# Softplus behind the weights' splitting in a last stage, and two output tiles in a stage of heads

## The chip, the cores and the metric

The program runs on one Trainium2 chip, on all 8 of its cores at once. Each core computes 4 of the 32 batch elements and no core exchanges data with another. The time of a run is that of its slowest core, in device microseconds. A core has five engines with a queue of instructions each: TensorE (PE, matrix products), VectorE (DVE), ScalarE (ACT), GpSimd (POOL) and SyncE (SP), which here issues all DMA transfers. An engine works its queue strictly in order and waits at semaphores for the others.

## The reference, cut to what matters

Two layers, each an attention block and a feed-forward block with a residual sum, on x of shape (32, 128, 1024). The change lies in the second layer's attention and in its feed-forward block:

```python
def _L1_xattn_ref(query, key, value, Wq, Wk, Wv, Wo):       # 32 heads of 32 columns, 8 of keys and values
    q = (query @ Wq)...; k = (key @ Wk)...; v = (value @ Wv)...
    probs = jax.nn.softmax(jnp.einsum('bhqd,bhkd->bhqk', q, k) * scale, axis=-1)
    out = jnp.einsum('bhqk,bhkd->bhqd', probs, v)
    return out @ Wo                                         # 1024 x 1024
def _L1_ffn_ref(x, sign, scale):
    s = jax.nn.softplus(scale)                              # scale is one number
    return jnp.einsum('bsi,io->bso', x, sign) * s           # sign is 1024 x 1024, of +1 and -1
x = x + _L1_xattn_ref(_layernorm(x), ctx_4096, ctx_4096, ...)
x = x + _L1_ffn_ref(_layernorm(x), L1_ffn_sign, L1_ffn_scale)
```

## The kernel before, in words

The program is three blocks of hand-ordered queues, one after the other: layer 0's attention; the heads (layer 0's feed-forward block and layer 1's attention heads, `layer0_ffn_layer1_heads`); and the last stage (`layer1_out_and_ffn`: the product with Wo, the residual sum, a layer norm, the product with sign). At a block's end all engines meet, and the next block's instructions begin when the last has arrived. Nothing is scheduled by a program: the order of each engine's queue is the order of the code.

Products are made in a split form. A matrix of fp32 numbers is rounded to a high part (ScalarE, a copy into the rounded type) and the rest becomes a low part (a subtraction, by VectorE or GpSimd); `product` (line 87, matmuls at lines 89 to 91) then issues three matmuls for each pair of tiles: high by high, high by low, low by high. Wo and sign are each 8 tiles of 128 x 1024. Their raw numbers are loaded in the heads (line 1069, eight transfers of 1 MB in all), but they are split in the last stage: high parts by ScalarE at line 1887, low parts by VectorE at line 1930, the 8 tiles of Wo first, then the 8 of sign.

The heads. For each batch element the 8 groups of heads are scored, made probabilities and transposed, and the outputs gather in one PSUM bank, 4 groups at a time. ScalarE copies the bank to SBUF twice per batch element (`copy_out`, line 1432), into halves 0 and 1 of the tile `b_o`, and SP stores the tile to DRAM (line 1076, to `o_scratch`). There is one such tile, so the copies of a batch element first wait for the store of the one before (line 1431). Between the two copies of the last batch element stand, on ScalarE, one exponential and four copies of transposed probabilities (line 1427), and on TensorE three groups of four transposes (line 1245) and the product with the values (line 1259).

The last stage. SP loads the scale (line 1769), then o and x2 for the first two batch elements (lines 1774 and 1776). ScalarE's queue begins with the softplus of the scale, `ln(1 + exp(-|scale|))`, an Exp and a Ln on one column (lines 1880 and 1882), which waits for two small instructions of VectorE on the loaded scale (lines 1922 and 1924). Then it rounds the first o (`split_o`, line 1877), the 8 tiles of Wo, the second o, and the 8 tiles of sign. GpSimd makes o's low part (line 1803). TensorE's first product, o of the first batch element by Wo (tile `c_o_wide`), waits for o's low part once and then, in its first half of columns, for each low tile of Wo in turn: 8 tiles, three matmuls each, and a second half of 24 matmuls after it. VectorE adds x2 to it at line 1912 (`add_o`), which in its queue stands behind the 8 low tiles of Wo and the first 5 of sign; the other 3 follow. `add_o` releases GpSimd's layer norm (lines 1809 to 1815), ScalarE's normalized rows (line 1897), their transposes (line 1855) and the next product with Wo, which takes the same PSUM tile. The four batch elements then follow one another, and VectorE's last instruction for each (line 1947) makes y, which SP stores.

Of the kernel before, what the change touches and what calls it, by code (L numbers as in the profile page):

```python
# [39 lines left out]
KVD = KV1 * D1  # L40
UQ = UH + BOT
MASKED = 1e30
GELU_C = 0.7978845608028654
GELU_A = 0.044715

# [838 lines left out]
def layer0_ffn_layer1_heads(nc, sems, w, ffn_weights, wide_weights, next_raw, next_loaded, keep, rows, x1_dram, kv_dram, x2_dram, o_dram):  # L884
# [6 lines left out]
    with ExitStack() as ctx:  # L891
        def sb(name, shape, dt=F32):
            return ctx.enter_context(nc.sbuf_tensor(f"b_{name}", shape, dt))
# [62 lines left out]
        s_inv = [sb(f"s_inv{r}", [P, REP]) for r in range(2)]  # L956
        prob = sb("prob", [P, 4, GCOL])
        probT = [sb(f"probT{r}", [P, GCOL]) for r in range(4)]
        o_sb = sb("o", [P, 2, HALF])

        s_load = sem("loaded")
        s_raw = [sem(f"raw_loaded{n}") for n in range(KT)]
# [75 lines left out]
        def _(sp):  # L1038
# [24 lines left out]
            def turn(eng, before, i, qk, ffn, first):  # L1063
                if i is not None and i.index == OWN - 1:

                    need(sp, q_ready, i, 2)
                    for name, tile, loaded in zip(("L1_xattn_Wo", "L1_ffn_sign"), next_raw, next_loaded):
                        for n in range(0, KT, 2):
                            sp.dma_start(tile[:, n:n + 2], w[name][:, n:n + 2]).then_inc(loaded, 16)
                if first is not None:  # L1070
                    load_x1(first)
                if before is not None:
                    if qk is not None:
                        load_kv(qk)
                    need(sp, o_copied, before, 2)
                    sp.dma_start(o_dram[before.index], o_sb[:, :, :].rearrange("p a b -> p (a b)")).then_inc(o_out.sems[before.odd], 16)
                if ffn is not None:
                    need(sp, x2_made, ffn, 1)
                    sp.dma_start(x2_dram[ffn.index], x2[ffn.odd][:, :]).then_inc(x2_out.sems[ffn.odd], 16)
# [231 lines left out]
        def _(act):  # L1311
# [116 lines left out]

            def copy_out(i, n):
                need(act, o_ready, i, n + 1)  # L1430
                need(act, o_out, i.before(1), 1)
                nc.scalar.copy(o_sb[:, n], out_bank[:, :]).then_inc(o_copied.sem, 1)

            def start(eng, i):
                make_h(i)
# [266 lines left out]
def layer1_out_and_ffn(nc, sems, w, wide_weights, weights_raw, weights_loaded, x2_dram, o_dram, out, y_out):  # L1702

    with ExitStack() as ctx:
# [168 lines left out]
        def _(act):  # L1873
# [2 lines left out]
                need(act, o_ready, i.before(2), 1)  # L1876
                nc.scalar.copy(o_hl[i.odd][0][:, :, :].rearrange("p t c -> p (t c)"), o_in_sb[i.odd][:, :]).then_inc(o_high.sem, 1)

            act.wait_ge(s_soft_dve, 2)
            nc.scalar.activation(soft[:, 2:3], soft[:, 1:2], ACT.Exp, scale=-1.0).then_inc(s_soft_act, 1)  # L1880
            act.wait_ge(s_soft_act, 1)
            nc.scalar.activation(soft[:, 3:4], soft[:, 2:3], ACT.Ln, bias=1.0).then_inc(s_soft_act, 1)  # L1882
            split_o(Batch(0))
            for loaded, raw, (high, low) in zip(weights_loaded, weights_raw, (wo, sign)):
                act.wait_ge(loaded, 16 * KT // 2)
                for n in range(KT):
                    nc.scalar.copy(high[:, n], raw[:, n]).then_inc(s_high, 1)
                if high is wo[0]:
                    split_o(Batch(1))

            def fill(eng, i):
                pass
# [14 lines left out]
        def _(dve):  # L1907
# [10 lines left out]
                nc.vector.memset(carrier[:, :], 0.0)  # L1918
                nc.vector.bn_aggr(ln_mv[:, :], ln_stats[:, :, :]).then_inc(ln_step.sem, 1)

            dve.wait_ge(s_scale, 16)
            nc.vector.tensor_scalar(soft[:, 4:5], soft[:, 0:1], -1.0, None, ALU.mult).then_inc(s_soft_dve, 1)
            dve.wait_ge(s_soft_dve, 1)
            nc.vector.tensor_tensor(soft[:, 1:2], soft[:, 0:1], soft[:, 4:5], ALU.max).then_inc(s_soft_dve, 1)
            dve.wait_ge(s_soft_act, 2)
            nc.vector.tensor_scalar(soft[:, 4:5], soft[:, 0:1], 0.0, soft[:, 3:4], ALU.max, ALU.add).then_inc(s_soft_dve, 1)
            for n in range(2 * KT):
                dve.wait_ge(s_high, n + 1)
                high, low = (m[:, n % KT] for m in (wo if n < KT else sign))
                nc.vector.tensor_tensor(low, weights_raw[n // KT][:, n % KT], high.bitcast(F32), ALU.subtract).then_inc(s_low, 1)  # L1930
                if n == 2 * KT - 4:
                    add_o(Batch(0))
            dve.wait_ge(s_soft_dve, 3)
            dve.wait_ge(s_low, 2 * KT)

# [122 lines left out]
```

## Time and profile before

| | |
|---|---|
| median of the runs shown | 1404.36 us (1401.78 to 1589.52, 3 runs) |
| profiled execution: its own time | 1401.48 us |
| its longest span, core 4 | 1399.7 us (the cores: 1388.8 to 1399.7) |
| PE / DVE / ACT / POOL busy, share of the span | 92% / 82% / 67% / 71% |
| last stage on core 4 | from 1283.55 us to the end |

The profile is one execution of the program; times count from the core's first instruction. "Busy" is the share of the span in which an engine executed something. A time in brackets behind a row of a timeline is how long the engine stood idle before it, and after the arrow stands what released it. The spans of the 8 cores differ by up to 11 us, so the slowest core can be another one after a change.

### The profile page before, as it was taken

To read this page: it belongs to the slowest core of one execution; us is meant where nothing else is said; L and a number is where in the kernel's file an instruction comes from. 1 tells how busy PE (TensorE), PEld (TensorE's weight loads), DVE (VectorE), ACT (ScalarE), POOL (GpSimd) and SP (SyncE) were. 2 spreads that over 40 slices of the span, in tenths; PEclk is the share of its full clock that TensorE was granted. 3 is DMA by queue.
4 is the path that set the end of the run, shared out by engine and by line. 5 is a ranking of instruction groups with operands and counts; after the bars stand their busy time and mean duration, and the time that the engine had idled before them with its cause. 6 is when DMAs were issued, how large, how long until landed. Compare 5 with 4: busy or idle time off the path is not lost. (4 is left out here: it accounts for less than half of the span.)

```text
span 1399.7 us, 19396 instructions; the slowest of 8 cores (1388.8 to 1399.7 us)
## 1 busy us (share of the span) xinstructions
PE 1284.0 (92%) x6442; PEld 957.8 (68%) x6442; DVE 1153.0 (82%) x1573; ACT 942.0 (67%) x1561; POOL 990.5 (71%) x771
## 2 busy tenths in 40 slices
PE   4899999999999999999999999999895588983898
PEld 2577777777777777777777777777674466651686
DVE  4899999999999999999999999999732678983612
ACT  4587787878878878787787878877642446654410
POOL 2589999899999999999999899998852213232210
PEclk9999999999999999999999999999996699996999
DMA  4766566655545565555455555547514201054020
GB/s 128 143 142 145 151 144 129 128 113 126 130 106 106 125 129 124 106 137 120 106 111 130 128 115 121 136 91 174 101 53 134 85 30 37 25 179 181 0 75 30
DMA packets 166183, 156.57 MB, mean 112 GB/s; under 512 B 11842, under 2 KB 145796, under 8 KB 164804
## 3 DMA queue, kind: packets, MB, share of 16 engines
q1 hardware_dynamic: 166084, 155.33, 46.6%
q8 instruction: 52, 0.85, 0.3%
q14 instruction: 47, 0.39, 0.1%
HBM read 78.74 MB, written 9.44 MB: 63 GB/s over the span
## 5 line engine op out<-in xcount | busy, mean ns | idle before, releaser
L435 POOL TENSOR_TENSOR a_q_T_lo<-a_q_T_raw,a_q_T_hi 128x512 fp32r<-128x512 f32 x256 | 328.9, 1285 | 60.9 <-ACT a_q_T_raw L675 60.9
L507 PE MATMUL a_qT_and_c<-a_k_expT,a_ctxT 128*128 128x512 f32 x512 | 266.8, 603 | 4.9 <-issue 4.2
L427 POOL TENSOR_TENSOR a_q_sm<-a_q_sm,a_q_inv 128x1024 f32<-128x1024 f32 x128 | 246.3, 1924 | 8.0 <-DVE a_q_inv L790 8.0
L674 ACT CAST a_q_T_hi<-a_qT_and_c 128x512 fp32r<-128x512 f32 x256 | 149.8, 585 | 99.1 <-PE a_qT_and_c L515 96.2
L660 ACT ACTIVATE a_k_exp<-a_k_bank,a_k_neg 128x1024 f32<-128x1024 f32 x126 | 141.2, 1121 | 46.7 <-DVE a_k_neg L766 46.6
L515 PEld LDWEIGHTS a_qT_and_c<-a_ident,a_q_sm 128*128 128x128 f32 x1024 | 125.6, 143 | 67.4 <-issue 59.0
L766 DVE TENSOR_REDUCE a_k_neg<-a_k_bank 128x1 f32<-128x1024 f32 x126 | 150.2, 1192 | 19.9 <-PE a_k_bank L91 19.9
L786 DVE TENSOR_REDUCE a_q_sum<-a_q_sm 128x16 f32<-128x1024 f32 x128 | 153.7, 1201 | 13.4 <-ACT a_q_sm L665 13.4
L780 DVE TENSOR_TENSOR a_q_sm<-a_q_wide,a_q_neg 128x1024 f32<-128x1024 f32 x128 | 156.7, 1224 | 4.4
L777 DVE TENSOR_REDUCE a_q_neg<-a_q_wide 128x16 f32<-128x1024 f32 x128 | 150.6, 1176 | 10.5 <-PE a_q_wide L91 10.5
L515 PE MATMUL a_qT_and_c<-a_ident,a_q_sm 128*128 128x128 f32 x1024 | 155.4, 274 | 2.0 <-ACT a_q_T_raw L675 2.0
L772 DVE STREAM_TRANSPOSE a_k_blocks<-a_k_exp 128x1024 f32<-128x1024 f32 x128 | 154.7, 1227 | 0.2
L89 PE MATMUL a_k_bank<-a_ctx_hi,a_wkT_hi 128*128 128x512 f32 x252 | 131.0, 520 | 24.1 <-ACT a_k_exp L660 13.1
L675 ACT COPY a_q_T_raw<-a_qT_and_c 128x512 f32<-128x512 f32 x256 | 152.5, 596 | 0.0
L665 ACT ACTIVATE a_q_sm<-a_q_sm 128x1024 f32<-128x1024 f32 x128 | 136.3, 1065 | 5.0 <-DVE a_q_sm L780 5.0
L89 PE MATMUL a_q_wide<-a_wqT_hi,a_xn_hl_hi 128*128 128x512 f32 x256 | 112.0, 438 | 0.7 <-DVE a_q_sm L780 0.7
L507 PEld LDWEIGHTS a_qT_and_c<-a_k_expT,a_ctxT 128*128 128x128 f32 x512 | 89.8, 191 | 24.3 <-issue 11.1
L90 PE MATMUL a_q_wide<-a_wqT_lo,a_xn_hl_hi 128*128 128x512 f32 x256 | 101.6, 397 | 0.0
L91 PE MATMUL a_q_wide<-a_wqT_hi,a_xn_hl_lo 128*128 128x512 f32 x256 | 101.3, 396 | 0.0
L91 PE MATMUL a_k_bank<-a_ctx_hi,a_wkT_lo 128*128 128x512 f32 x252 | 101.2, 402 | 0.0
L91 PE MATMUL a_o_bank<-a_q_T_hi,a_mix_hl_lo 128*128 128x512 f32 x256 | 100.7, 393 | 0.0
L90 PE MATMUL a_k_bank<-a_ctx_lo,a_wkT_hi 128*128 128x512 f32 x252 | 100.6, 399 | 0.0
(274 smaller groups left out, 2899.7 us busy)
## 6 DMA issues: line engine op xcount, KB each, us to landing
a_k_expT<-a_k_blocks SPq DMA_DIRECT2D x512, 128.0 KB, 3.2
a_ctx_raw<-in_ctx_dram SPq DMA_DIRECT2D x32, 512.0 KB, 7.7
a_x<-in_x_dram SPq DMA_DIRECT2D x32, 512.0 KB, 6.8
a_ctxT<-in_ctx_T_dram SPq DMA_DIRECT2D x32, 512.0 KB, 5.0
b_wq_raw<-in_L_xattn_Wq_dram SPq DMA_DIRECT2D x8, 512.0 KB, 11.4
wo_raw<-in_L_xattn_Wo_dram SPq DMA_DIRECT2D x4, 1024.0 KB, 11.2
sign_raw<-in_L_ffn_sign_dram SPq DMA_DIRECT2D x4, 1024.0 KB, 20.7
x_scratch<-a_o SPq DMA_DIRECT2D x4, 512.0 KB, 2.6
```

The source lines that it names most:

```text
L89: nc.tensor.matmul(out, lhs[0], rhs[0], start=first, stop=False)
L90: nc.tensor.matmul(out, lhs[0], rhs[1], start=False, stop=False)
L91: return nc.tensor.matmul(out, lhs[1], rhs[0], start=False, stop=last)
L427: nc.gpsimd.tensor_tensor(sm, sm, q_inv[n % 2][:, :].unsqueeze(2).to_broadcast([P, 2 * H0, D0]), ALU.mult).then_inc(q_normed, 1)
L435: nc.gpsimd.tensor_tensor(lo, raw, hi.bitcast(F32), ALU.subtract).then_inc(q_low, 1)
L507: nc.tensor.matmul(c_bank[:, :], ctxT[i % 2][:, m], k_expT[i % 2][:, m], start=(m == 0), stop=(m == KT - 1)).then_inc(c_step, 1)
L515: mm = nc.tensor.transpose(qT_bank[:, t * P:(t + 1) * P], q_sm[s // 2 % NPAIR][:, at:at + P], ident[:, :])
L675: nc.scalar.copy(raw, qT_bank[:, :]).then_inc(q_stored, 1)
L772: nc.vector.transpose(k_blocks[i % 2][:, :, t], k_exp[t % NKE][:, :].rearrange("p (b n) -> p b n", n=QUAD)).then_inc(k_turned, 1)
L777: nc.vector.tensor_reduce(q_neg[n % 2][:, :], qv, AX.X, ALU.max, negate=True).then_inc(q_maxed, 1)
L780: nc.vector.tensor_tensor(q_sm[n % NPAIR][:, :].rearrange("p (h d) -> p h d", d=D0), qv, q_neg[n % 2][:, :].unsqueeze(2).to_broadcast([P, ...
L786: nc.vector.tensor_reduce(q_sum[n % 2][:, :], q_sm[n % NPAIR][:, :].rearrange("p (h d) -> p h d", d=D0), AX.X, ALU.add).then_inc(q_summed, 1)
```

## The change

In the heads, `o_sb` becomes two tiles, used in turn: the copies of a batch element wait for the store of the one before the last instead of the last one. In the last stage, ScalarE rounds the first 4 tiles of Wo before it rounds the first o (`WO_FIRST`), then the other 4, the second o and the 8 tiles of sign, and the softplus comes behind all of these. On VectorE the two instructions that prepare the softplus stand behind the 8th low tile of Wo, and the third, which finishes it, behind the last low tile of sign. Nothing else is changed; no instruction is added or removed.

```diff
+WO_FIRST = 4
...
-        o_sb = sb("o", [P, 2, HALF])
+        o_sb = [sb(f"o_{p}", [P, 2, HALF]) for p in range(2)]
...
-                    sp.dma_start(o_dram[before.index], o_sb[:, :, :].rearrange("p a b -> p (a b)")).then_inc(o_out.sems[before.odd], 16)
+                    sp.dma_start(o_dram[before.index], o_sb[before.odd][:, :, :].rearrange("p a b -> p (a b)")).then_inc(o_out.sems[before.odd], 16)
...
                 need(act, o_ready, i, n + 1)
-                need(act, o_out, i.before(1), 1)
-                nc.scalar.copy(o_sb[:, n], out_bank[:, :]).then_inc(o_copied.sem, 1)
+                need(act, o_out, i.before(2), 1)
+                nc.scalar.copy(o_sb[i.odd][:, n], out_bank[:, :]).then_inc(o_copied.sem, 1)
...
-            act.wait_ge(s_soft_dve, 2)
-            nc.scalar.activation(soft[:, 2:3], soft[:, 1:2], ACT.Exp, scale=-1.0).then_inc(s_soft_act, 1)
-            act.wait_ge(s_soft_act, 1)
-            nc.scalar.activation(soft[:, 3:4], soft[:, 2:3], ACT.Ln, bias=1.0).then_inc(s_soft_act, 1)
-            split_o(Batch(0))
+            def softplus():
+                act.wait_ge(s_soft_dve, 2)
+                nc.scalar.activation(soft[:, 2:3], soft[:, 1:2], ACT.Exp, scale=-1.0).then_inc(s_soft_act, 1)
+                act.wait_ge(s_soft_act, 1)
+                nc.scalar.activation(soft[:, 3:4], soft[:, 2:3], ACT.Ln, bias=1.0).then_inc(s_soft_act, 1)
+
             for loaded, raw, (high, low) in zip(weights_loaded, weights_raw, (wo, sign)):
                 act.wait_ge(loaded, 16 * KT // 2)
                 for n in range(KT):
+                    if high is wo[0] and n == WO_FIRST:
+                        split_o(Batch(0))
                     nc.scalar.copy(high[:, n], raw[:, n]).then_inc(s_high, 1)
                 if high is wo[0]:
                     split_o(Batch(1))
+            softplus()
...
-            dve.wait_ge(s_scale, 16)
-            nc.vector.tensor_scalar(soft[:, 4:5], soft[:, 0:1], -1.0, None, ALU.mult).then_inc(s_soft_dve, 1)
-            dve.wait_ge(s_soft_dve, 1)
-            nc.vector.tensor_tensor(soft[:, 1:2], soft[:, 0:1], soft[:, 4:5], ALU.max).then_inc(s_soft_dve, 1)
-            dve.wait_ge(s_soft_act, 2)
-            nc.vector.tensor_scalar(soft[:, 4:5], soft[:, 0:1], 0.0, soft[:, 3:4], ALU.max, ALU.add).then_inc(s_soft_dve, 1)
             for n in range(2 * KT):
...
                 if n == 2 * KT - 4:
                     add_o(Batch(0))
+                if n == KT - 1:
+                    dve.wait_ge(s_scale, 16)
+                    nc.vector.tensor_scalar(soft[:, 4:5], soft[:, 0:1], -1.0, None, ALU.mult).then_inc(s_soft_dve, 1)
+                    dve.wait_ge(s_soft_dve, 1)
+                    nc.vector.tensor_tensor(soft[:, 1:2], soft[:, 0:1], soft[:, 4:5], ALU.max).then_inc(s_soft_dve, 1)
+            dve.wait_ge(s_soft_act, 2)
+            nc.vector.tensor_scalar(soft[:, 4:5], soft[:, 0:1], 0.0, soft[:, 3:4], ALU.max, ALU.add).then_inc(s_soft_dve, 1)
```

The three places where this moves instructions. First, ScalarE's queue at the end of the heads, the last batch element, with the semaphores that each instruction waits for (`b_o_ready`: the bank is complete; `b_o_out_e` and `b_o_out_o`: the stores of the even and of the odd batch elements). Before:

```order
L1432 COPY b_o<-b_out 128x512 [waits b_o_out_e,b_o_ready]
L1419 ACTIVATE b_prob<-b_prob 128x512 [waits b_s_less]
L1427 COPY b_probT<-b_turn 128x512 [waits b_o_ready,b_p_turned]
L1427 COPY b_probT<-b_turn 128x512 [waits b_p_turned] x3
L1432 COPY b_o<-b_out 128x512 [waits b_o_out_e,b_o_ready]
```

And now:

```order
L1433 COPY b_o<-b_out 128x512 [waits b_o_out_o,b_o_ready]
L1420 ACTIVATE b_prob<-b_prob 128x512 [waits b_s_less]
L1428 COPY b_probT<-b_turn 128x512 [waits b_o_ready,b_p_turned]
L1428 COPY b_probT<-b_turn 128x512 [waits b_p_turned] x3
L1433 COPY b_o<-b_out 128x512 [waits b_o_out_o,b_o_ready]
```

The order is the same; the last batch element (number 3) waits for the store of number 1 where it waited for that of number 2. Second, ScalarE's queue as the last stage begins (`c_wo_hi` and `c_sign_hi` are the weights' high parts, `c_o_hl_hi` is o's, `c_soft` the softplus). Before:

```order
L1880 ACTIVATE c_soft<-c_soft 128x1
L1882 ACT_TABLE_LOAD
L1882 ACTIVATE c_soft<-c_soft 128x1
L1877 CAST c_o_hl_hi<-c_o 128x1024
L1887 CAST c_wo_hi<-wo_raw 128x1024 x8
L1877 CAST c_o_hl_hi<-c_o 128x1024
L1887 CAST c_sign_hi<-sign_raw 128x1024 x8
```

And now:

```order
L1891 CAST c_wo_hi<-wo_raw 128x1024 x4
L1878 CAST c_o_hl_hi<-c_o 128x1024
L1891 CAST c_wo_hi<-wo_raw 128x1024 x4
L1878 CAST c_o_hl_hi<-c_o 128x1024
L1891 CAST c_sign_hi<-sign_raw 128x1024 x8
L1882 ACTIVATE c_soft<-c_soft 128x1
L1884 ACT_TABLE_LOAD
```

Four of Wo's tiles moved ahead of o, and the softplus with its table load moved from the front to behind sign. Third, VectorE's queue in the same place (`wide_weights` are the low parts, `c_x_0` is the sum of `add_o`). Before:

```order
L1922 TENSOR_SCALAR c_soft<-c_soft 128x1
L1924 TENSOR_TENSOR c_soft<-c_soft 128x1
L1926 TENSOR_SCALAR c_soft<-c_soft 128x1
L1930 TENSOR_TENSOR wide_weights<-wo_raw,c_wo_hi 128x1024 x8
L1930 TENSOR_TENSOR wide_weights<-sign_raw,c_sign_hi 128x1024 x5
L1912 TENSOR_TENSOR c_x_0<-c_o_wide,c_x_0 128x1024
```

And now:

```order
L1929 TENSOR_TENSOR wide_weights<-wo_raw,c_wo_hi 128x1024 x8
L1934 TENSOR_SCALAR c_soft<-c_soft 128x1
L1936 TENSOR_TENSOR c_soft<-c_soft 128x1
L1929 TENSOR_TENSOR wide_weights<-sign_raw,c_sign_hi 128x1024 x5
L1917 TENSOR_TENSOR c_x_0<-c_o_wide,c_x_0 128x1024
```

The low tiles lead the queue, two of the small instructions stand in their middle, and the third (line 1938 now) stands behind the last three tiles of sign.

## Rows read from the trace of the kernel before

**Rows 1.** The view of all cores: span and granted TensorE clock of two cores.

```profile
core 4: 1399.7 us, clock 0.962
...
core 7: 1397.9 us, clock 0.967
```

**Rows 2.** Chain of waits, core 4, 1220 to 1400: start us, us, what.

```profile
1283.55 2.74 DMA c_soft<-in_L_ffn_scale_dram
1286.92 1.28 ACT L1882
...
1309.12 0.23 PE c_o_wide L90
...
1309.62 1.23 DVE c_x L1912
```

**Rows 3.** Timeline of ACT, core 4: start us, us, engine, line, op [idle before <-releaser].

```profile
1270.65 0.58 ACT L1432 COPY b_o<-b_out 128x512 f32<-128x512 f32 x1 [4.93 <-DMA o_scratch<-b_o]
...
1279.85 0.58 ACT L1432 COPY b_o<-b_out 128x512 f32<-128x512 f32 x1 [2.05 <-PE b_out L1259]
```

**Rows 4.** Timeline of PE, core 4, in the heads' last batch.

```profile
1265.89 1.06 PE L1259 MATMUL b_out<-b_probT,b_kv 128*32 128x512 f32 x8
1272.38 1.08 PE L1245 MATMUL b_turn<-b_ident,b_prob 128*128 128x128 f32 x4 [5.43 <-ACT b_probT L1427]
```

**Rows 5.** Timeline of ACT, core 1, the heads' last two output copies.

```profile
1262.63 0.59 ACT L1432 COPY b_o<-b_out 128x512 f32<-128x512 f32 x1 [1.30 <-PE b_out L1259]
...
1270.46 0.59 ACT L1432 COPY b_o<-b_out 128x512 f32<-128x512 f32 x1 [2.05 <-PE b_out L1259]
```

**Rows 6.** Timeline of ACT, core 7, the same two copies.

```profile
1268.23 0.59 ACT L1432 COPY b_o<-b_out 128x512 f32<-128x512 f32 x1 [1.76 <-DMA o_scratch<-b_o]
...
1276.51 0.59 ACT L1432 COPY b_o<-b_out 128x512 f32<-128x512 f32 x1 [2.05 <-PE b_out L1259]
```

**Rows 7.** Timeline of all engines, core 4, as the heads' block begins.

```profile
1064.63 0.34 SPq L1043 DMA_DIRECT2D b_bu<-in_L_ffn_bu_dram  x1
...
1064.65 2.32 ACT L1312 CAST b_uq_high<-ffn_uq_raw 128x2560 fp32r<-128x2560 f32 x1 [2.56 <-PEq L153]
```

**Rows 8.** Timeline of ACT, core 4, last stage: o's high part, then Wo's.

```profile
1288.32 1.03 ACT L1877 CAST c_o_hl_hi<-c_o 128x1024 fp32r<-128x1024 f32 x1
1289.26 7.67 ACT L1887 CAST c_wo_hi<-wo_raw 128x1024 fp32r<-128x1024 f32 x8
...
1297.78 7.69 ACT L1887 CAST c_sign_hi<-sign_raw 128x1024 fp32r<-128x1024 f32 x8
```

**Rows 9.** DMA issues, core 4, o's first load: line, count, KB, us to landing.

```profile
c_o<-o_scratch SPq DMA_DIRECT2D x1, 512.0 KB, 4.2
```

**Rows 10.** Timeline of POOL, core 4, last stage: o's low parts.

```profile
1289.49 2.35 POOL L1803 TENSOR_TENSOR c_o_hl_lo<-c_o,c_o_hl_hi 128x1024 fp32r<-128x1024 f32 x1 [5.13 <-ACT c_o_hl_hi L1877]
1297.96 2.88 POOL L1803 TENSOR_TENSOR c_o_hl_lo<-c_o,c_o_hl_hi 128x1024 fp32r<-128x1024 f32 x1 [6.12 <-ACT c_o_hl_hi L1877]
```

**Rows 11.** Timeline of DVE, core 4, last stage.

```profile
1290.33 12.73 DVE L1930 TENSOR_TENSOR wide_weights<-wo_raw,c_wo_hi 128x1024 fp32r<-128x1024 f32 x8 [1.67 <-ACT c_wo_hi L1887]
1302.99 5.75 DVE L1930 TENSOR_TENSOR wide_weights<-sign_raw,c_sign_hi 128x1024 fp32r<-128x1024 f32 x5
```

**Rows 12.** Timeline of DVE, core 4, 1290 to 1291.5: its first low half alone.

```profile
1290.33 2.60 DVE L1930 TENSOR_TENSOR wide_weights<-wo_raw,c_wo_hi 128x1024 fp32r<-128x1024 f32 x1 [1.67 <-ACT c_wo_hi L1887]
```

**Rows 13.** Timeline of PE, core 4, first output product.

```profile
1293.07 0.76 PE L89 MATMUL c_o_wide<-c_wo_hi,c_o_hl_hi 128*128 128x512 f32 x1 [13.29 <-DVE wide_weights L1930]
...
1297.05 0.51 PE L89 MATMUL c_o_wide<-c_wo_hi,c_o_hl_hi 128*128 128x512 f32 x1
```

**Rows 14.** Timeline of PE, core 4, from 1297.

```profile
1301.98 0.50 PE L89 MATMUL c_o_wide<-c_wo_hi,c_o_hl_hi 128*128 128x512 f32 x1 [2.36 <-DVE wide_weights L1930]
```

**Rows 15.** Timeline of SP, core 7, first issue of the last stage.

```profile
1280.25 0.34 SPq L1769 DMA_DIRECT2D c_soft<-in_L_ffn_scale_dram  x1
```

**Rows 16.** Timeline of DVE, core 7, end of the first output product.

```profile
1307.77 1.23 DVE L1912 TENSOR_TENSOR c_x<-c_o_wide,c_x 128x1024 f32<-128x1024 f32 x1 [2.26 <-PE c_o_wide L91]
```


## Prediction

> **What bounds the kernel now.** I read first the view of all cores [rows 1]. The run takes the time of the slowest core: that is core 4, with a span of 1399.7 us, but core 7 stands only 1.8 us behind it, so a gain counts only as far as both have it. Then the chain of waits from the end of core 4 backwards [rows 2]. In the last stage it leads from the load of the scale through ScalarE's table load and VectorE's low tiles into TensorE, which from then on is busy nearly without a gap. Only the stage's first 26 us, up to `add_o`, can therefore change, and the end of the heads before it. Then the timelines of these two places on core 4 [rows 3, 4, 8, 10 to 14], and the same places on cores 1 and 7 [rows 5, 6, 15, 16], which are a free comparison: core 1's output copy waited for no store.
>
> **Part 1, two output tiles.** On core 4 ScalarE stood idle for 4.93 us before the last batch element's first output copy, until the store of the batch element before had landed [rows 3]. The product that it copies was complete at 1265.89 + 1.06 = 1266.95 us [rows 4]; the copy began at 1270.65. The store that it waits for now was issued a whole batch element earlier, ahead of the weights' loads, so the copy can begin at 1267.0: 3.65 us less. The exponential and the four copies of probabilities behind it, VectorE's sum, GpSimd's scaling and TensorE's transposes all wait for ScalarE, so the whole tail of the heads moves with it. On core 4 the second copy followed the first after 9.20 us [rows 3], on core 7 after 8.28 [rows 6], on core 1 after 7.83 [rows 5]: the longer TensorE had stood idle before (5.43 us on core 4 [rows 4]), the slower its next transposes, which took 1.08 us for four. With the short wait I take core 7's 8.28, another 0.9 us. Part 1 on core 4: 4.6 us, between 3.65 and 5.0 (core 1's 7.83).
>
> On core 7 the wait for the store was 1.76 us [rows 6], of which core 1 spends 1.30 on its product alone [rows 5]. What goes is 0.5 us, and at most 0.9 if the interval shrinks to 7.83 too.
>
> **Part 2, the last stage.** I count from its start, T: 1283.55 us on core 4 [rows 2], 1280.25 on core 7 [rows 15]. `add_o` began at T + 26.07 on core 4 [rows 2] and at T + 27.52 on core 7 [rows 16].
>
> ScalarE no longer begins with a wait. How soon a block's first instruction starts is seen where the heads begin: its cast starts 0.02 us after SP's first issue [rows 7]. Eight tiles take 7.67 us, one copy 1.03 of it, so one tile costs 0.95 and four end at T + 4.0 [rows 8].
>
> Then ScalarE wants o, and here the softplus is not what it waited for alone: o's load is issued at T + 0.4 (behind the scale's issue of 0.34 us, as on core 7 [rows 15]) and needs 4.2 us [rows 9], so o is there at T + 4.6. Before, the copy began at 1288.32 = T + 4.77 [rows 8]. **Moving the softplus away gives o's high part nothing, or 0.1 us.** What the change gives is that the first 4 us of ScalarE and VectorE, which were empty, now hold four tiles of Wo.
>
> VectorE: before, the first low tile began 1.07 us after ScalarE's copy [rows 8, 11], so now at T + 1.2. Five tiles of sign took 5.75 us and one alone 1.21 (the stretch of five is 4 steps and one tile), so a step is 1.135 us [rows 11]; four low tiles end at T + 5.8. GpSimd's low part of o began 1.17 us after ScalarE's copy and took 2.35 us [rows 8, 10]: now T + 5.9 to T + 8.3. The fifth low tile waits for its high tile (T + 6.7) and then for GpSimd: the first one before, which met the same subtraction in the same way, took 2.60 us and ended at T + 9.4 [rows 12]; the fifth will do the same.
>
> That row speaks for one engine being shut out while the other works. The Trainium skill, page "SBUF — State Buffer", section "Who interferes with whom", states it as a lock: a VectorE instruction with two inputs in SBUF and a GpSimd instruction that reads SBUF exclude each other, and the later one to issue waits for the whole of the other. The two rows agree in size (2.60 against 1.21, and GpSimd's second subtraction 2.88 against 2.35 where VectorE was under way [rows 10]). By that rule the change, which gives VectorE work ahead of GpSimd, could make GpSimd wait for one low tile; by the rows that is 0.5 us (2.88 less 2.35), by a whole tile 1.2, and TensorE's start and the sum would lose as much.
>
> TensorE: its first product waited until the first low tile, 1293.07 = T + 9.52 [rows 13]. Now four low tiles are long ready and only o's low part is awaited: T + 8.4, which is 1.1 us. Its first nine matmuls took 3.98 us (1293.07 to 1297.05 [rows 13]); later ones follow each other after 0.23 [rows 2]. Before, it then waited for low tiles, 2.36 us in one place [rows 14]. Now the low tiles lead: numbers 6 and 7 end at T + 10.5 and T + 11.6, GpSimd's second subtraction takes its turn to T + 13.9, the eighth ends at T + 15.0, and TensorE asks for the eighth at T + 8.4 + 3.98 + 12 x 0.23 = T + 15.1. So 48 matmuls run through: 3.98 + 39 x 0.23 and 0.25 for the last make 13.2 us, and the product ends at T + 21.6. VectorE has two small instructions (0.63 us passed for them and the exponential together [rows 2], of which I take 0.35) and five tiles of sign (5.75) from T + 15.0 and ends at T + 21.1. `add_o` starts at T + 21.6: **4.4 us earlier on core 4, 5.9 on core 7**, whose product had lost another 1.45 us to slow matmuls behind the gap. Bounds on core 4: 3.2 (GpSimd's subtraction one tile of 1.21 us late) and 4.9 (VectorE's 21.1 plus 0.1, if TensorE were faster).
>
> The softplus now follows sign: ScalarE rounds the second o to T + 10.5, sign takes 7.69 [rows 8], and the softplus, which with its table load of 1.28 took 2.03 us from the scale's landing at 1286.29 to o's copy [rows 2, 8], ends at T + 20.2. ScalarE's next work follows `add_o`, later than T + 26, and VectorE's third small instruction stands behind the last low tile, so some 6 us cover it; without the cover it would cost 2.0. The Wo tiles are covered in the same way by o's load. SP and GpSimd get no new instruction, and everything behind `add_o` moves with it.
>
> **The sum.** Core 4: 1399.7 - 4.6 - 4.4 = 1390.7. Core 7: 1397.9 - 0.5 - 5.9 = 1391.5, now the slowest. The span falls by 8.2 us and the profiled execution's own 1401.48 to 1393.3. That execution lies 0.3 us below the fastest of the runs shown and 2.9 below their median, so I forecast **1394 us**, 0.7% less than 1404.36. Its own range, from the bounds of both parts and this spread, is 1390 to 1397. A difference under 2%, or 28 us, is about what a measurement of this kernel cannot tell from none.
>
> **The rivals.**
>
> VectorE stays the bound of the first product. Its finish at T + 21.1 is only 0.5 us ahead of TensorE's; if it falls back, the product takes its 16.55 us as before and only the start's 1.1 us is won. Core 7: 1397.9 - 0.5 - 1.1 = 1396.3, and 1.8 around it makes 1398. For it speaks the gap of 2.36 us, against it the four tiles' lead. Chance 0.12.
>
> The heads' end does not move: another wait, such as the last store behind the others, takes the place of the one removed. Then only part 2 counts: core 4 at 1395.3, the run at 1397. Against it: core 1, without the wait, shows the shorter interval [rows 5]. Chance 0.06.
>
> It gets slower: VectorE shuts GpSimd out. If the fourth low tile ends later than T + 6.7, VectorE finds its next tile ready each time and GpSimd might get no turn until VectorE stops at `add_o`: nine more steps, to T + 17.3. TensorE then starts at T + 19.8 and ends at T + 33.0, 5.5 us later than before on core 7; 1397.9 - 0.5 + 5.5 + 1.8 gives 1404.7, 3 us above the profiled execution. Against it: GpSimd's second subtraction, asked for amid VectorE's back-to-back tiles, came through after one of them [rows 10]; and I put the fourth tile's end at T + 5.8. Chance 0.03.
>
> **The chances.** The forecast 0.75, the rivals 0.21, 0.04 for what I do not see. The range that should hold the time is 1389 to 1400: it takes in the first two rivals and leaves out the third. All these lie within 2%: faster by more 0.02, within 0.96, slower by more 0.02.
>
> **What would show it.** In the changed kernel's profile: on core 4 no wait for a store before the last batch element's output copies, and 8.3 us or less between the two; ScalarE's first tile of Wo at the stage's start; o's high part at T + 4.7, unchanged; TensorE's first product at T + 8.4, with no gap, and `add_o` at T + 21.6 on both cores; a table load behind sign with ScalarE idle after it. The forecast is wrong if o lands later, if the low tiles are late at the eighth, or if another core has kept a wait that I have not looked at.

## The result, and the profile after

The changed kernel's median is **1394.11 us** (5 runs, 1391.9 to 1424.03) against 1404.36 before; the ratio is 0.9938, 95% interval 0.9921 to 0.9954: about 0.6% faster, and within 2%, as forecast. This ratio and all that follow leave out the runs in which half of the cores or all ran clearly longer at a lower granted clock, such as that of 1424.03 us. Its profiled execution took 1394.11 us with a longest span of 1392.3. The view of all cores of the kernel after, which answers to [rows 1]:

```profile
core 0: 1389.3 us, clock 0.964
core 1: 1383.0 us, clock 0.972
core 2: 1385.4 us, clock 0.968
core 3: 1392.3 us, clock 0.962
core 4: 1384.6 us, clock 0.965
core 5: 1390.2 us, clock 0.962
core 6: 1390.1 us, clock 0.962
core 7: 1383.8 us, clock 0.969
```

Core 3 is now the slowest; core 4, slowest before, has lost 15 us and core 7 14. The change accounts for 8.7 of core 4's 15, as the following rows and the table show. First ScalarE's last output copies in the heads, core 4, kernel after (timeline, columns as in [rows 3]: start us, us, what, idle before and releaser):

```profile
1245.31 0.57 ACT L1433 COPY b_o<-b_out 128x512 f32<-128x512 f32 x1
...
1258.87 0.59 ACT L1433 COPY b_o<-b_out 128x512 f32<-128x512 f32 x1 [1.30 <-PE b_out L1260]
...
1267.17 0.59 ACT L1433 COPY b_o<-b_out 128x512 f32<-128x512 f32 x1 [2.05 <-PE b_out L1260]
```

The wait for the store ([rows 3], 4.93 us) is gone: what is left is the product's own 1.30, on all eight cores, and the interval between the two copies is 8.30 us on core 4, where it was 9.20. It is not 8.30 everywhere: it is 8.28 to 8.30 on cores 0, 4 and 6 and 8.58 to 8.76 on the other five. TensorE's transposes in it, core 4 and then core 1 of the kernel after:

```profile
1260.60 0.63 PE L1246 MATMUL b_turn<-b_ident,b_prob 128*128 128x128 f32 x4 [1.80 <-ACT b_probT L1428]
1261.99 0.64 PE L1246 MATMUL b_turn<-b_ident,b_prob 128*128 128x128 f32 x4 [0.77 <-ACT b_probT L1428]
1263.40 1.09 PE L1246 MATMUL b_turn<-b_ident,b_prob 128*128 128x128 f32 x4 [0.77 <-ACT b_probT L1428]
```

```profile
1259.91 0.63 PE L1246 MATMUL b_turn<-b_ident,b_prob 128*128 128x128 f32 x4 [1.80 <-ACT b_probT L1428]
1261.30 1.09 PE L1246 MATMUL b_turn<-b_ident,b_prob 128*128 128x128 f32 x4 [0.77 <-ACT b_probT L1428]
1263.15 1.09 PE L1246 MATMUL b_turn<-b_ident,b_prob 128*128 128x128 f32 x4 [0.77 <-ACT b_probT L1428]
```

After the same 1.80 us of idling, one of three groups is slow on core 4 and two on core 1; in the slow ones the granted clock is at its lower level (0.50).

The first row of ScalarE's copies above is the second copy of the batch element before. Up to there no output copy waited for a store in the kernel before either, so the change had nothing to save. In the kernel before that copy stood here on core 4:

```profile
1253.47 0.57 ACT L1432 COPY b_o<-b_out 128x512 f32<-128x512 f32 x1
```

So core 4 reached even that point 8.2 us earlier in this execution. That is not the change: in a second profiled execution of the changed kernel (e5 below) the same copy of core 4 came at 1251.30, and in e2, with one output tile as before, at 1245.34. The cores' times up to the heads' end differ by several us from one execution to the next.

The last stage, ScalarE's timeline, first core 4 and then core 3 of the kernel after (it answers to [rows 8]; T is 1270.89 and 1278.12 us):

```profile
1270.90 3.89 ACT L1891 CAST c_wo_hi<-wo_raw 128x1024 fp32r<-128x1024 f32 x4 [3.15 <-PEq L892]
1275.90 1.04 ACT L1878 CAST c_o_hl_hi<-c_o 128x1024 fp32r<-128x1024 f32 x1 [1.12 <-DMA c_o<-o_scratch]
```

```profile
1278.13 3.88 ACT L1891 CAST c_wo_hi<-wo_raw 128x1024 fp32r<-128x1024 f32 x4 [3.19 <-PEq L892]
1285.43 1.04 ACT L1878 CAST c_o_hl_hi<-c_o 128x1024 fp32r<-128x1024 f32 x1 [3.41 <-DMA c_o<-o_scratch]
...
1298.92 1.28 ACT L1884 ACT_TABLE_LOAD   x1
```

On both, four tiles of Wo start 0.01 us after SP's first issue and the table load has moved behind sign. On core 3, o's high part then waits 3.41 us for o's load and comes at T + 7.31; on core 4 the wait is 1.12 and it comes at T + 5.01. VectorE, GpSimd and TensorE on core 3 (timelines; they answer to [rows 10 to 13]):

```profile
1286.61 2.35 POOL L1804 TENSOR_TENSOR c_o_hl_lo<-c_o,c_o_hl_hi 128x1024 fp32r<-128x1024 f32 x1 [7.68 <-ACT c_o_hl_hi L1878]
1291.29 3.28 POOL L1804 TENSOR_TENSOR c_o_hl_lo<-c_o,c_o_hl_hi 128x1024 fp32r<-128x1024 f32 x1 [2.33 <-ACT c_o_hl_hi L1878]
```

```profile
1279.21 4.63 DVE L1929 TENSOR_TENSOR wide_weights<-wo_raw,c_wo_hi 128x1024 fp32r<-128x1024 f32 x4 [11.38 <-ACT c_wo_hi L1891]
1287.45 8.21 DVE L1929 TENSOR_TENSOR wide_weights<-wo_raw,c_wo_hi 128x1024 fp32r<-128x1024 f32 x4 [3.61 <-ACT c_wo_hi L1891]
...
1302.22 1.23 DVE L1917 TENSOR_TENSOR c_x<-c_o_wide,c_x 128x1024 f32<-128x1024 f32 x1 [0.62 <-PE c_o_wide L92]
```

```profile
1289.07 0.77 PE L90 MATMUL c_o_wide<-c_wo_hi,c_o_hl_hi 128*128 128x512 f32 x1 [14.77 <-POOL c_o_hl_lo L1804]
```

TensorE is released by GpSimd's low part of o, no longer by a low tile ([rows 13]), and runs 13.15 us without the gap of [rows 14]; VectorE is done 0.62 us before it. On the eight cores the product takes 13.15 to 14.11 us, since its first 9 to 14 matmuls follow each other after 0.43 us, at the lower clock (granted 0.50), and the later ones after 0.23. `add_o` starts at T + 24.10. Where did the span's 7.4 us come from? Slowest core before (4) against slowest core after (3), in stretches that end at the rows above:

| stretch | before, core 4 | after, core 3 | difference | core 4 on both sides |
|---|---|---|---|---|
| to the second copy of the last batch element but one | 1253.47 | 1252.24 | -1.23 | -8.16 |
| from there to the last stage's start T | 30.08 | 25.88 | -4.20 | 30.08 to 25.58: -4.50 |
| T to `add_o` | 26.07 | 24.10 | -1.97 | 26.07 to 21.84: -4.23 |
| `add_o` to the last output | 85.68 | 85.70 | 0.0 | 85.68 to 87.50: +1.8 |

The core that mattered spent 2 us less in this stretch than the slowest core before, not the 4.2 less that the same edit brought core 4.

### The profile page after: what moved, and what is told of

Read it like the earlier page. It is cut to its first block and busy times, and to the rows that moved or that the text cites. A ratio compares the mean times of both kernels' runs of the same rounds, so it can differ in the third digit from the quotient of the medians.

```text
span 1392.3 us, 19394 instructions; the slowest of 8 cores (1383.0 to 1392.3 us)
## 1 busy us (share of the span) xinstructions
PE 1285.0 (92%) x6442; PEld 958.7 (69%) x6442; DVE 1155.1 (83%) x1573; ACT 943.1 (68%) x1561; POOL 991.8 (71%) x771
## 3 DMA queue, kind: packets, MB, share of 16 engines
HBM read 78.74 MB, written 9.44 MB: 63 GB/s over the span
## 5 line engine op out<-in xcount | busy, mean ns | idle before, releaser
L90 PE MATMUL a_k_bank<-a_ctx_hi,a_wkT_hi 128*128 128x512 f32 x252 | 131.7, 523 | 21.6 <-ACT a_k_exp L661 11.2
```

The lines of the kernel that those rows point to most:

```text
L90: nc.tensor.matmul(out, lhs[0], rhs[0], start=first, stop=False)
```

## The experiments

**Theory:** part 1 takes away a store's wait where there is one, part 2 gains by the four tiles of Wo ahead of o and not by moving the softplus, and from then on o's landing sets TensorE's start. **Rivals:** the softplus did wait for something worth 4 us; the scale's load ahead of o's is what makes o late; VectorE's tiles shut GpSimd out. In the table, "to T" starts at the copy of the stretch above; all but the ratio are means over the 8 cores of the profiled execution, in us, in brackets their range. A ratio stands against runs of the kernel before made beside it: e1 to e4 share theirs, e5 to e8 theirs, and e9 and e10 theirs.

| run | ratio, 95% | to T | T to o's high part | T to TensorE | T to `add_o` | rest |
|---|---|---|---|---|---|---|
| before | 1 | 27.07 (25.1-30.1) | 4.92 | 9.67 | 26.40 | 86.10 |
| after | 0.9938 (0.9921-0.9954) | 25.88 | 5.31 (4.6-7.3) | 8.95 | 22.58 (21.5-24.1) | 86.11 |
| e1 part 1 alone | 0.9991 (0.9975-1.0008) | 26.01 | 5.87 | 10.63 | 27.62 | 85.69 |
| e2 part 2 alone | 0.9962 (0.9947-0.9977) | 26.76 (26.0-28.7) | 4.98 | 8.62 | 22.38 | 85.89 |
| e3 o first | 0.9993 (0.9980-1.0006) | 25.89 | 4.94 | 9.71 | 26.58 | 85.98 |
| e4 scale last | 0.9951 (0.9934-0.9968) | 25.89 | 4.67 (4.2-5.2) | 8.33 | 21.91 | 86.49 |
| e5 after, again | 0.9951 (0.9937-0.9964) | 25.80 | 5.15 (4.6-7.0) | 8.80 | 22.29 | 86.64 |
| e6 o after Wo | 0.9980 (0.9968-0.9991) | 25.66 | 7.59 | 12.58 | 26.39 | 85.79 |
| e7 order spread | 0.9956 (0.9942-0.9969) | 25.75 | 4.57 (3.9-6.0) | 8.21 | 21.65 | 87.56 |
| e8 o loaded early | 0.9945 (0.9931-0.9958) | 25.73 | 0.07 | 4.83 | 19.20 | 87.63 |
| e9 e8, tiles wait | 0.9933 (0.9919-0.9947) | 25.82 | 0.07 | 4.83 | 19.20 | 86.18 |
| e10 after, tiles wait | 0.9940 (0.9925-0.9954) | 25.63 | 4.75 | 8.39 | 21.63 | 85.02 |

**e1 and e2, each part alone.** e1 keeps the two output tiles and puts softplus, o and VectorE's small instructions back; e2 keeps the last stage and goes back to one output tile:

```diff
-        o_sb = [sb(f"o_{p}", [P, 2, HALF]) for p in range(2)]
+        o_sb = sb("o", [P, 2, HALF])
...
-                need(act, o_out, i.before(2), 1)
+                need(act, o_out, i.before(1), 1)
```

> The two output tiles alone, the last stage as in the kernel before. Theory: the wait for the store goes on every core, so from the second output copy of batch element 2 to the start of the last stage every core takes 25.5 to 26.1 us (25.1 to 30.1 before, 25.6 to 26.1 in the changed kernel); the last stage up to add_o keeps its 26 to 27.5 us. Time 1399 to 1402 us against about 1402.8 of the undisturbed runs before: the gain is that of the slowest core, 1 to 4 us. Rival (another wait takes its place, the heads' end does not move): the interval stays up to 30 us on some cores and the time at 1402 to 1403.

> The last stage as changed, one output tile in the heads as before. Theory: up to add_o the last stage takes 21.5 to 24.1 us as in the changed kernel, and the heads' last interval spreads again over 25 to 30 us; the time is 1397 to 1400 us. Rival (the last stage gave little and the two output tiles nearly all): 1401 to 1403.

Part 1 alone can't be told from no change (0.9991). To T it takes 1.1 us off the mean core, and that stretch is 25.6 to 26.4 us on all cores, nearly as expected. But in e1's profiled execution the loads of the scale and of o landed later (o after 5.6 to 6.1 us on three cores; o's high part at T + 5.87 on the mean), and `add_o` came at T + 26.2 to 29.8 where 26 to 27.5 was expected, which took the gain back there; whether that is why the ratio shows none, one trace can't say. Part 2 alone gives 0.4%, with `add_o` at T + 22.38; its median, 1396.5 us, lies just under the 1397 to 1400 expected. The product of the two ratios is 0.9953, beside 0.9938 and 0.9951 for both together. That agrees with parts that add up, but what part 1 adds to part 2 lies within the intervals: the time saved that is shown is part 2's.

**e3, o's high part first**, softplus still at the end:

```diff
-WO_FIRST = 4
+WO_FIRST = 0
```

> The changed kernel with o rounded ahead of all tiles of Wo (0 tiles first in place of 4); the softplus stays behind sign. Theory (taking the softplus off the front gives o nothing, since o itself lands no sooner; the gain is the four tiles that fill the wait): o's high part at 4.7 to 7 us after the stage's start, TensorE's first product 4.7 us after that as before, add_o at 26 to 27.5 us; time 1399 to 1402. Rival (the softplus itself held the stage up by its 2.0 us): o's high part at 2.7 us and add_o at about 24 us on every core; time 1396 to 1398.

ScalarE's and TensorE's timelines, core 6 (the slowest) of e3:

```profile
1288.56 1.04 ACT L1878 CAST c_o_hl_hi<-c_o 128x1024 fp32r<-128x1024 f32 x1 [7.81 <-DMA c_o<-o_scratch]
```

```profile
1293.33 0.77 PE L90 MATMUL c_o_wide<-c_wo_hi,c_o_hl_hi 128*128 128x512 f32 x1 [13.23 <-DVE wide_weights L1929]
```

ScalarE stands idle until o lands, TensorE waits for the first low tile again, at T + 9.44, and `add_o` is back at T + 26.58 on the mean, as in the kernel before with its softplus in front (26.40). The rival that the softplus cost the stage something falls: moving it gave nothing, and all that part 2 gives comes from the four tiles in ScalarE's empty time.

**e4, the scale's load behind o's and x2's:**

```diff
-            sp.dma_start(soft[:, 0:1], w["L1_ffn_scale"].partition_broadcast(P)).then_inc(s_scale, 16)
-
...
+                sp.dma_start(soft[:, 0:1], w["L1_ffn_scale"].partition_broadcast(P)).then_inc(s_scale, 16)
```

> The changed kernel with the load of the scale issued behind the first four loads of o and x2, where it was ahead of them. Theory (the scale's load of 128 rows of 4 bytes, which took 2.8 us to land on core 4 and 5.4 on core 3 of the changed kernel, delays o's load, which stands behind it in the same rings): o lands 3.2 to 4 us after its issue on all cores (4.2 to 6.9 in the changed kernel), TensorE's first product starts 7.5 to 8.3 us after the stage's start, add_o at 21 to 22 us on all cores, now set by VectorE; time 1391 to 1393.5 (changed kernel 1394.1). Rival (o's load is late because other cores load at the same time, or because the transfers start late whatever comes first): landing stays spread over 4.2 to 6.9 us and the time at 1394.

**e5, the changed kernel once more**, beside e6 to e8:

> The changed kernel itself once more, beside the next three. Both theories: 1393 to 1396 us; o lands 4.2 to 7 us after its issue, add_o at 21.5 to 24 us after the stage's start, on the cores where o is late at the upper end.

With the scale last, o's load still takes 4.2 to 5.1 us from issue to landing, not the 3.2 to 4 of the theory; it is issued 0.4 us earlier, and that is about what o's high part gains at the mean (4.67 against 5.31 and 5.15, of which the latest core in each execution makes 0.3). The ratio equals e5's. No core of e4 was as late as the latest of the changed kernel, but in e7, which has the scale last too, core 3's o took 6.0 us. So the scale's load is not needed to make o late. The latest core is core 3 in one execution of the changed kernel (6.9 us) and core 4 in the other (6.6 us, o's high part at T + 7.04). The view by windows, kernel after, core 3 (stretch; its length; busy us of PE, PEld, DVE, ACT and POOL with counts; PEclk; DMA share; GB/s), with core 5 under it:

```profile
1280.00:1282.00 2.00, 0.00 (x0) 0.00 (x0) 2.00 (x3) 2.00 (x3) 0.00 (x0) 0.50 0.02 4
1282.00:1284.00 2.00, 0.00 (x0) 0.00 (x0) 1.84 (x2) 0.02 (x1) 0.00 (x0) 0.50 0.58 225
```

```profile
1279.60:1281.60 2.00, 0.00 (x0) 0.00 (x0) 2.00 (x3) 2.00 (x3) 0.00 (x0) 0.50 0.84 240
```

Core 3 issued o's load at 1278.51 and its DMA engines moved next to nothing until 1282; core 5's were at work about 2 us after T. What held core 3's transfers back no run shows; that other cores' loads did, the rival of e4, is neither shown nor excluded.

**e6, o behind all 8 tiles of Wo:** gives VectorE the longest lead, so that GpSimd would be shut out if it can be.

```diff
-WO_FIRST = 4
...
-                    if high is wo[0] and n == WO_FIRST:
-                        split_o(Batch(0))
...
                 if high is wo[0]:
+                    split_o(Batch(0))
                     split_o(Batch(1))
```

> The changed kernel with all 8 tiles of Wo rounded ahead of o (8 in place of 4). Theory (GpSimd gets its turn after one of VectorE's tiles): o's high part at 7.7 to 7.9 us after the stage's start, GpSimd's subtraction begins within 1.2 us of it and takes up to 3.4, TensorE's first product starts at 12 to 12.8 us with all low tiles coming in time, add_o at 25 to 26 us, 3 us later than with 4 tiles; time 1396 to 1399. Rival (VectorE, which then has its next tile ready each time, shuts GpSimd out until it stops at add_o): TensorE starts at about 20 us, add_o at 33, time above 1404.

GpSimd and VectorE, core 1 (the slowest) of e6:

```profile
1287.56 7.11 POOL L1803 TENSOR_TENSOR c_o_hl_lo<-c_o,c_o_hl_hi 128x1024 fp32r<-128x1024 f32 x2 [7.95 <-ACT c_o_hl_hi L1877]
```

```profile
1279.88 9.17 DVE L1927 TENSOR_TENSOR wide_weights<-wo_raw,c_wo_hi 128x1024 fp32r<-128x1024 f32 x8 [10.61 <-ACT c_wo_hi L1888]
...
1289.15 2.13 DVE L1934 TENSOR_TENSOR c_soft<-c_soft 128x1 f32<-128x1 f32 x1
```

GpSimd began 1.18 us after ScalarE's copy, as always ([rows 10]: 1.17), with VectorE amid its tiles; its two subtractions took 7.11 us together, and a VectorE instruction on one column took 2.13 us instead of 0.16. TensorE started at T + 12.58, not at 20, and `add_o` came at T + 26.1 to 26.6, a little after the 25 to 26 expected. Here the engines take turns, one instruction each, and neither is shut out: the slower rival falls. The Trainium skill, page "SBUF — State Buffer", section "Who interferes with whom", has a VectorE instruction with two inputs in SBUF contend with a GpSimd instruction that reads SBUF, for ports under an exclusive lock. These rows agree: 7.11 us for two subtractions is twice 2.35 + 1.2, a tile ahead of each.

**e7 and e8, the start made earlier.** e7: scale last, three tiles of Wo ahead of o, the second o behind the fourth tile of sign, `add_o` behind the third tile of sign. e8: on top of it the first o is loaded in the heads, behind the weights, into a tile of its own, and is rounded first; `add_o` behind the second tile of sign.

```diff
+                    need(sp, o_out, Batch(0), 1)
+                    sp.dma_start(next_o[:, :], o_dram[0]).then_inc(next_loaded[0], 16)
...
-                if n == 2 * KT - 4:
+                if n == 2 * KT - 7:
                     add_o(Batch(0))
```

> The changed kernel with four edits of the last stage: the scale's load behind the others, 3 tiles of Wo ahead of o in place of 4, the second o rounded behind 4 tiles of sign in place of behind Wo, and add_o behind the 3rd low tile of sign in place of the 5th. Theory (in the changed kernel VectorE, whose last tile before add_o ended 0.6 us before TensorE's product, is the second bound, and GpSimd's second subtraction costs it 2.2 us there): with that out of its way TensorE alone sets add_o, 13.2 us after its start: 21 to 21.8 us after the stage's start on all cores, 0.5 to 2 us less; time 1391.5 to 1393.5. Rival (no gain: o's landing sets all): add_o stays at 21.5 to 24 us, time as the changed kernel.

> The same, but the first o is loaded in the heads, behind the weights, into a tile of its own, and rounded ahead of Wo. Theory (o's landing is what sets TensorE's start): o's high part at 0.1 us after the stage's start, TensorE's first product at 4.8 to 5.2 us, paced by VectorE's low tiles at 1.14 us through its first half, add_o at 18.5 to 19.5 us on all cores, some 3.5 us less than in the changed kernel; time 1389 to 1391.5. Rival (VectorE sets the product's end whatever o does): add_o at 21 to 22 us, time 1392 to 1394.

e7 brings `add_o` 0.6 us forward on the mean (T + 20.4 to 23.1, not 21 to 21.8 on all cores), and the rest takes it back. e8 shows that o's landing was the wait: without it TensorE starts at T + 4.83 and `add_o` at T + 19.19 to 19.22 on every core, 3.1 us earlier than in e5 and 2.4 earlier than in e7, and the spread between cores is gone. The ratio moves only from 0.9951 to 0.9945, and the median of 1394.35 us misses the 1389 to 1391.5 expected, since the rest behind `add_o` grows by 1.0 us on the mean. Two things do that. One is a clock drop (last section), on five cores where e5 had four: 0.2 of the 1.0. The other, 0.9 us on the cores without a drop (86.55 against 85.69), is GpSimd's first layer norm, core 3 of e8:

```profile
1301.05 1.06 POOL L1819 TENSOR_TENSOR c_ln<-c_ln_mv,c_consts 128x1 f32<-128x1 f32 x1 [5.78 <-DVE c_ln_mv L1933]
1302.18 1.42 POOL L1821 TENSOR_TENSOR c_ln<-c_ln,c_consts 128x1 f32<-128x1 f32 x1
1303.68 0.70 POOL L1823 TENSOR_TENSOR c_ln<-c_ln_mv,c_consts 128x1 f32<-128x1 f32 x1
1304.46 1.06 POOL L1825 TENSOR_TENSOR c_ln<-c_ln 128x1 f32<-128x1 f32 x1
...
1316.36 0.19 POOL L1819 TENSOR_TENSOR c_ln<-c_ln_mv,c_consts 128x1 f32<-128x1 f32 x1 [6.13 <-DVE c_ln_mv L1933]
1316.63 0.55 POOL L1821 TENSOR_TENSOR c_ln<-c_ln,c_consts 128x1 f32<-128x1 f32 x1
```

Between VectorE's six remaining tiles the four operations take 1.06, 1.42, 0.70 and 1.06 us; in the next batch element, with VectorE idle, the first two take 0.19 and 0.55. In the changed kernel three tiles remain, and only the fourth operation is short (0.19); e7, with five, has the times and the rest of e8.

**e9 and e10, tiles that wait for the norm.** e9 is e8 with `add_o` one tile later and VectorE's last three tiles behind the first norm; e10 is the changed kernel with its last two tiles behind it:

```diff
                 dve.wait_ge(s_high, n + 1)
+                if n == 2 * KT - 2:                  # e9: 2 * KT - 3
+                    need(dve, ln_rs, Batch(0), 4)
```

> The kernel with the first o loaded in the heads, with two more edits: add_o stands behind the third sign tile (it was behind the second), and VectorE's last three sign tiles wait until GpSimd's first layer norm is done. Theory (what the earlier start gave was partly given back in the first layer norm, whose four small operations took 0.19, 0.55, 0.19 and 0.19 us where VectorE was idle, and 1.06, 1.42, 0.70 and 1.06 between VectorE's six tiles): add_o stays at T+19.2 to 19.4, GpSimd's last small operation ends 3.2 us after add_o's start or a little later instead of 7.3 (3.9 at most), ScalarE's normed tile follows at once, the first transposes wait for TensorE's own product (7.1 us after add_o) instead of 8.66, VectorE's first hT low starts 9.4 us after add_o instead of 10.9, and add_o to the last output takes 85.0 to 85.2, or 1.6 more where the last step's matmuls are slow; ratio about 0.9925 to 0.994. Rival (what is given back is given back later, since TensorE is the bound from add_o on and the second o's low half or the tiles put off come late in turn): add_o to the last output stays at 86.5 or more and the ratio stays at 0.9945.

> The changed kernel with one edit: VectorE's last two sign tiles wait until GpSimd's first layer norm is done. Same theory: add_o as in the changed kernel (T+21.4 to 24.1), GpSimd's last small operation ends about 5.0 us after add_o's start instead of 6.5, the first transposes start 7.15 us after add_o instead of 7.8, and add_o to the last output takes 85.0 instead of 85.7 (1.6 more where the last step is slow): about 0.7 us, ratio 0.993 to 0.9945. Rival: the tiles put off end later than the second hT low could start, so the 85.7 stay.

GpSimd, core 3 of e10:

```profile
1301.75 1.06 POOL L1810 TENSOR_TENSOR c_ln<-c_ln_mv,c_consts 128x1 f32<-128x1 f32 x1 [10.53 <-DVE c_ln_mv L1924]
1302.89 0.55 POOL L1812 TENSOR_TENSOR c_ln<-c_ln,c_consts 128x1 f32<-128x1 f32 x1
1303.52 0.19 POOL L1814 TENSOR_TENSOR c_ln<-c_ln_mv,c_consts 128x1 f32<-128x1 f32 x1
1303.79 0.19 POOL L1816 TENSOR_TENSOR c_ln<-c_ln 128x1 f32<-128x1 f32 x1
```

In e10 the norm ends 5.1 us after `add_o`'s start (1298.88), not 6.5; the transposes start after 6.97 us without waiting for ScalarE, and the rest is 84.76 to 84.80 us on six cores (85.06 and 86.38 on two), 0.9 less than the 85.68 to 85.70 of the changed kernel's undisturbed cores, a little more than the 0.7 expected. In e9 the rest is 85.18 where it was 86.55, but two of the expected times were missed: the norm ended 6.0 us after `add_o`, since two tiles stand ahead of the wait and each cost one operation a turn, and the three tiles put off ran into GpSimd's next subtraction (5.71 us for three), so the first hT low part began 11.9 us after `add_o` instead of 9.4. TensorE had the second output product to do meanwhile. Both are 0.6 to 0.7% faster than the kernel before; none of after, e5, e8, e9 and e10 can be told from another by its ratio, so what the traces show of the norm does not show in the time.

## Why the prediction held, and where it did not

- **What bounds the kernel** held: only the heads' end and the first 26 us of the last stage changed; `add_o` to the last output is 85.68 before and 85.70 after on the slowest cores.
- **Part 1** held on core 4: no wait for a store, 8.30 us between the copies (8.28 taken), 4.5 us in all (4.6). The interval's part of it, 0.9 us, rested on a rule that did not hold, that TensorE's transposes are the slower the longer it had stood idle: after 1.80 us of idling on every core the interval is 8.28 to 8.76, so 8.30 on core 4 was partly luck. On the mean core part 1 is 1.2 us, and alone it does not show in the time (e1): what it is worth hangs on whether the slowest core is one that waited.
- **"Moving the softplus away gives o's high part nothing"** held, shown by e3.
- **The chain of part 2** held on core 4: GpSimd at T + 6.2 (5.9), TensorE T + 8.66 (8.4), product 13.2 us without a gap (13.2), VectorE done at T + 21.2 (21.1), `add_o` T + 21.84 (21.6); 4.2 us against 4.4. On core 7, with o 0.7 us later than taken and a product of 13.66 us, `add_o` came at T + 22.63, 1.0 later than forecast.
- **The mis-sized term is o's landing.** It was taken as 4.2 us for every core, from core 4's single row [rows 9]. The other cores of that trace have 4.1 to 4.4, so it could not have shown the spread. In the kernel after it measured 4.2 to 6.9, and on the core that set the end it was 6.9: o's high part at T + 7.31 instead of T + 4.7, `add_o` at T + 24.10 instead of 21.6. Core 3 won 2.3 us by part 2 (26.43 to 24.10), less than the lower bound of 3.2, which was for GpSimd one tile late. The last stage's code does not make the load late: e1, with the stage as it was before, has 5.6 to 6.1 us on three cores; e2, without part 1, has 5.3 on one, and e10, with both parts, 4.2 to 4.7 on all. Landings of 5.6 us and more came only in kernels with part 1, on 8 of the 64 cores of the eight traces that load o at T, and on none of the 16 of the kernel before and e2. Whether part 1 makes them likelier these counts do not settle; the last store was issued 3.1 to 3.6 us before T with it and 3.1 to 3.2 without.
- **Core 7 as the slowest** failed. Core 3, which the prediction did not look at, had waited 3.45 us for the store before and won 2.85 by part 1; it reached T last, 0.4 us behind core 5, and its late o made that 2.1 in the span. The cores change places by the several us that they differ upstream.
- **The sum** came out near partly by luck, as errors in the terms met a change upstream. Against core 4's account (4.6 and 4.4, 9.0 us) the change of slowest core left 4.2 and 2.0, 2.8 less; upstream, which the sum held fixed, gave 1.2. The span fell by 7.4 us (8.2 forecast with core 7), the execution's own time to 1394.11 (1393.3).
- **The rivals:** VectorE did not become the bound, but by 0.6 us only on three cores (0.5 taken) and by 1.1 to 1.6 on the others; another wait at the heads' end did not appear; GpSimd was not shut out, even with all 8 tiles ahead (e6).

## What to carry to other kernels

An engine that waits at a stage's start for a load can be given work that needs no load, and gains if another engine waits for that work. When the load itself becomes the bound, its landing must be taken as a spread over cores and executions, since the slowest core picks the upper end; here one execution did not show that spread. In a program on several cores, do the sum for every core, not for the two slowest: a part that saves 4 us on one core may save the program nothing. When the front is made earlier, look at what the moved work now stands beside: small operations of GpSimd between large ones of VectorE took more than five times as long here (1.06 us for 0.19), and a wait that keeps them apart won 0.9 us behind `add_o`, too little to show in the time.

## What the runs showed of the hardware

**Equal loads, unequal landings.** The same 512 KB load, issued at the same point, landed after 4.2 to 4.9 us on six cores of the kernel after, 5.6 on one and 6.9 on one, with that core's DMA engines all but idle for the first 3.5 us. The cause stays open.

**A clock that drops on some cores only.** In the last step TensorE stands idle for 2.36 us between its transposes and its last product, on every core of every run. The first matmuls after it, core 1 and then core 3 of e8 (timelines of PE):

```profile
1375.29 0.58 PE L90 MATMUL c_s_wide<-c_sign_hi,c_hT_hi 128*128 128x512 f32 x1 [2.36 <-DVE c_hT_lo L1956]
1375.66 0.63 PE L91 MATMUL c_s_wide<-wide_weights,c_hT_hi 128*128 128x512 f32 x1
1376.09 0.63 PE L92 MATMUL c_s_wide<-c_sign_hi,c_hT_lo 128*128 128x512 f32 x1
```

```profile
1373.40 0.50 PE L90 MATMUL c_s_wide<-c_sign_hi,c_hT_hi 128*128 128x512 f32 x1 [2.36 <-DVE c_hT_lo L1956]
1373.74 0.40 PE L91 MATMUL c_s_wide<-wide_weights,c_hT_hi 128*128 128x512 f32 x1
1373.98 0.40 PE L92 MATMUL c_s_wide<-c_sign_hi,c_hT_lo 128*128 128x512 f32 x1
```

On core 1 nine steps from one matmul to the next take 0.37 to 0.43 us, at the lower of the clock's two levels, and the mean granted clock of 1375 to 1380 is 0.66; on core 3 the steps behind the first take 0.23 us at 1.00. The last output comes 1.6 us later. On other cores the slow steps begin some matmuls after the idling, on core 6 of the kernel after with the seventh. The drop struck two cores of the kernel before, two and four in the two executions of the kernel after, none in e1's, four in e4's and five in each of e7's, e8's and e9's. As the same kernel has two and four, 1.6 us in one execution's rest are not to be put down to an edit; whether an earlier `add_o` makes the drop likelier, one execution of each kernel does not settle.
